# A decoder with two routed expert layers: a row buffer of sixteen, register reads in fours, and stores that take their places from the row buffer

**Profiler page.** One profiled execution on the slowest core, in us unless ns is written; L12 is line 12 of the kernel. 1 busy time (PEld: TensorE's weight loads), 2 busy tenths in 40 slices (PEclk: granted clock), 3 DMA queues, 4 the chain that ended last, 5 costly groups with the idle time before them and its releaser, 6 DMA issues.

```text
span 3307.4 us, 84910 instructions
## 1 busy us (share of the span) xinstructions
PE 2865.3 (87%) x27299; PEld 2275.2 (69%) x27299; DVE 2340.2 (71%) x6546; ACT 1826.0 (55%) x5345; POOL 1603.9 (48%) x1907
## 2 busy tenths in 40 slices
PE   4999979999999999976966999899996776399992
PEld 3666669999999999975754666566664444288871
DVE  6777756777777777777876665689996776455556
ACT  3555558787787787754642444455554332166661
POOL 2222243445545545435642333366664777677761
PEclk8999989999999999988986999899997778699996
DMA  7000000000000000023341000000002111333337
GB/s 213 15 10 13 10 9 6 6 13 15 14 13 15 14 13 12 13 65 83 93 129 39 1 0 0 22 23 22 22 17 72 53 52 56 84 99 99 99 97 276
DMA packets 183671, 157.74 MB, mean 48 GB/s; under 512 B 40944, under 2 KB 159168, under 8 KB 183232
## 3 DMA queue, kind: packets, MB, share of 16 engines
q1 hardware_dynamic: 158016, 101.54, 11.2%
q0 software_dynamic: 25344, 52.35, 4.8%
HBM read 89.79 MB, written 64.01 MB: 47 GB/s over the span
## 4 chain that ended last, share of the span: by engine, by line
PE 65%; DVE 12%; POOL 8%; issue 7%; DMA 4%; ACT 2%; SPq 1%; DVEq 1%; ACTq 0%; POOLq 0%
POOL moe_slots L1518 8%; PE PS L636 6%; PE PS L605 6%; PE PS L1719 6%; PE PS L1735 5%; PE PS L614 3%; PE PS L203 3%; PE PS L227 3%; PE PS L213 2%; PE PS L1727 2%; PE PS L178 2%; PE PS L941 2%; PE PS L593 2%; PE PS L971 2%; DMA moe_XS<-moe_slots 2%
## 5 line engine op out<-in xcount | busy, mean ns | idle before, releaser
L1812 POOL DMA_INDIRECT moe_results<-moe_Y,moe_target x408 | 393.2, 964 | 202.6 <-issue 90.8
L1518 POOL DMA_INDIRECT moe_slots<-moe_rows,moe_where x384 | 380.9, 992 | 156.0 <-issue 112.3
L689 ACT ACTIVATE cross_E<-PS,cross_neg_top 128x128 f32<-128x128 f32 x1024 | 361.0, 371 | 30.0 <-DVE cross_neg_top L749 28.9
L743 DVE TENSOR_REDUCE cross_top<-PS 128x4 f32<-128x512 f32 x256 | 176.8, 690 | 192.1 <-PE PS L605 190.6
L295 ACT ACTIVATE l_E<-l_E 128x512 f32<-128x512 f32 x256 | 161.6, 631 | 234.1 <-DVE l_E L358 232.5
L1719 PE MATMUL PS<-moe_expert_w,moe_xT 128*128 x816 | 290.6, 438 | 0.0
L636 PE MATMUL PS<-cross_B,cross_CT 128*128 128x128 f32 x2048 | 271.6, 276 | 12.2 <-DVE X L771 12.2
L636 PEld LDWEIGHTS PS<-cross_B,cross_CT 128*128 128x128 f32 x2048 | 260.4, 191 | 28.8 <-issue 13.8
L605 PE MATMUL PS<-cross_KVT,cross_QA 128*128 128x128 f32 x2048 | 271.3, 276 | 3.6 <-ACT cross_E L689 2.9
L454 POOL TENSOR_TENSOR l_K_own<-l_K,own 128x512 f32<-128x512 f32 x128 | 132.1, 1039 | 265.1 <-ACT l_K L285 183.8
L1735 PE MATMUL PS<-moe_expert_w,moe_HT 128*128 x1632 | 255.1, 279 | 0.1
(11 more groups left out here) (335 smaller groups left out, 8039.0 us busy)
## 6 DMA issues: line engine op xcount, KB each, us to landing
moe_XS<-moe_slots SPq DMA_DIRECT2D x408, 65.0 KB
moe_expert_w<-moe_results SPq DMA_DIRECT2D x16, 1024.0 KB, 9.8
moe_expert_w<-moe_results SPq DMA_DIRECT2D x16, 512.0 KB, 4.5
moe_results<-moe_Y,moe_target POOLq DMA_INDIRECT x408, 2.4
moe_slots<-moe_rows,moe_where POOLq DMA_INDIRECT x384, 2.3
craw<-in_ctx SPq DMA_DIRECT2D x32, 128.0 KB, 2.8
cross_C<-in_ctx SPq DMA_DIRECT2D x64, 64.0 KB, 2.3
l_cn<-in_ctx SPq DMA_DIRECT2D x16, 256.0 KB, 2.9
```

The source lines that it names most:

```text
L689: act.activation(E[:, u % E_RING, part], PS[:, S_BANK + u % 2, part], ACT.Exp, scale=SCALE, bias=neg_top[:, u % 2, p:p + 1], accum_out=tot ...
L743: dve.tensor_reduce(out=top[:, u % 2, :], in_=by_head(PS[:, S_BANK + u % 2, :]), axis=AX.X, op=ALU.max)\
L1518: pool.indirect_dma_start(out=rows_dram[:, :], out_offset=bass.IndirectOffsetOnAxis(ap=where[:, g % ROWS_RING, j, k:k + 1], axis=0), in_=r ...
L1812: pool.indirect_dma_start(out=y_dram[:, :], out_offset=bass.IndirectOffsetOnAxis(ap=target[:, x % Y_RING:x % Y_RING + 1], axis=0), in_=Y[: ...
```

**Starting point.**

| what | value |
|---|---|
| median of 3 runs | 3307.09 us (3301.55 to 3309.68) |
| the profiled execution: its own time | 3309.13 us |
| its span | 3307.4 us |
| PE busy | 2865.3 us (87%) |
| VectorE (DVE) busy | 2340.2 us (71%) |
| ScalarE (ACT) busy | 1826.0 us (55%) |
| POOL busy | 1603.9 us (48%) |
| stores of results (L1812) | 408, mean 964 ns, 393.2 us busy |
| loads of blocks (L1703) | 408 of 65.0 KB |
| copies of places (L1785) | 408, median 144 ns |
| first and last store of results | begun at 1520.4 and 3246.7 us |

**Computes.**

```python
# first: 8 experts, 2 per token, at most cap rows per expert
h = gelu(einsum('ecd,edf->ecf', buf, w1) + b1[:, None, :])        # f = 256
eo = einsum('ecf,efd->ecd', h, w2) + b2[:, None, :]
out = zeros_like(xf).at[st].add(eo_flat[slot] * w)                 # w: weight of the pick

# second: 16 experts, 4 per token, inner width 176
act = silu(einsum('th,eih->tei', x, gate_proj)) * einsum('th,eih->tei', x, up_proj)
y = einsum('tei,ehi,te->th', act, down_proj, combine_w)
```

**Modification.** Four things are changed in both expert layers. The row buffer has 16 places where it had 8. A load into it now waits for the store of the block that had its place, where it waited for that block's result and for the copy of its places. That copy, by VectorE into a tile `target`, is gone, with its semaphore: the indirect store takes the places from the row buffer. PE, SyncE and (first layer) VectorE read four table entries at once, every fourth block. Ahead of the loops, the one large store of spare rows goes first, before the wait for the tables, and the 8 or 16 stores whose address comes from a register have no check of bounds.

```diff
-    XS_RING, Y_RING, YL_RING, H_RING, FLIGHT, BODY, NTH = 8, 8, 4, 4, 4, 8, 34
+    XS_RING, Y_RING, YL_RING, H_RING, FLIGHT, BODY, NTH = 16, 8, 4, 4, 4, 8, 34
...
     def pads_sp(sp):
         sp.wait_ge(made, MADE)
+        sp.dma_start(rows_dram[SPARE:SPARE + E * 128, :].rearrange("(m p) f -> p m f", p=128), spare_row[:, :, :]).then_inc(padded, 16)
         sp.wait_ge(tables, PADS_AT)
         for e in range(E):
-            at = sp.value_load(pad_row[0:1, e:e + 1], min_val=e * REGION, max_val=e * REGION + TOKENS)
+            at = nc.values_load(pad_row[0:1, e:e + 1], engines=[mybir.EngineType.SP], min_val=e * REGION,
+                                max_val=e * REGION + TOKENS,
+                                skip_runtime_bounds_check_because="a region's first row plus a count of tokens")
             sp.dma_start(rows_dram[bass.ds(at, 128), :], spare_row[:, e, :]).then_inc(padded, 16)
-        sp.dma_start(rows_dram[SPARE:SPARE + E * 128, :].rearrange("(m p) f -> p m f", p=128), spare_row[:, :, :]).then_inc(padded, 16)
...
-    def load_sp(sp, b):
+    AT_ONCE = 4
+
+    def read_at(at, engine, table, b, last):
+        if b % AT_ONCE == 0 and exists(b):
+            values = nc.values_load_multi_w_load_instructions(table[0:1, b:b + AT_ONCE], engines=[engine],
+                                                              min_val=0, max_val=last,
+                                                              skip_runtime_bounds_check_because=TABLE_BOUND)[1]
+            at.update(zip(range(b, b + AT_ONCE), values))
+
+    def load_sp(sp, b, at):
         i, x = divmod(b, BODY)
         c = x % FLIGHT
         after(sp, block_loaded[c], 16 * (2 * i + x // FLIGHT))
-        after(sp, target_ready, b - XS_RING + 1)
-        after(sp, y_copied if gated else weighed, b - XS_RING + 1)
-        at = nc.values_load(row_at[0:1, b:b + 1], engines=[mybir.EngineType.SP], min_val=0, max_val=SPARE + (E - 1) * 128,
-                            skip_runtime_bounds_check_because="a region's first row plus 128 times the block's number in it")
-        sp.dma_start(XS[:, x % XS_RING, :], rows_dram[bass.ds(at, 128), :]).then_inc(block_loaded[c], 16)
+        after(sp, block_stored[c], 16 * ((b - XS_RING) // FLIGHT + 1))
+        sp.dma_start(XS[:, b % XS_RING, :], rows_dram[bass.ds(at, 128), :]).then_inc(block_loaded[c], 16)
...
-    def target_dve(dve, b):
+    def target_at(b):
+        return XS[:, b % XS_RING, PLACE:PLACE + 1].bitcast(INT32)
+
+    def y_dve(dve, b, at):
         x = b % BODY
         dve.wait_ge(y_ready, b + 1)
         y_free(dve, b)
-        dve.tensor_copy(target[:, x % Y_RING:x % Y_RING + 1], XS[:, x % XS_RING, PLACE:PLACE + 1].bitcast(INT32))\
-           .then_inc(target_ready, 1)
...
     def store_pool(pool, b):
...
         pool.wait_ge(y_copied if gated else weighed, b + 1)
-        pool.wait_ge(target_ready, b + 1)
         after(pool, block_stored[c], 16 * (2 * i + x // FLIGHT))
         pool.indirect_dma_start(
-            out=y_dram[:, :], out_offset=bass.IndirectOffsetOnAxis(ap=target[:, x % Y_RING:x % Y_RING + 1], axis=0),
+            out=y_dram[:, :], out_offset=bass.IndirectOffsetOnAxis(ap=target_at(b), axis=0),
             in_=Y[:, x % Y_RING, :], in_offset=None).then_inc(block_stored[c], 16)
...
-        at = {0: expert_at(mybir.EngineType.PE, weights_at, 0, STRIDE)}
+        at = {}
         for u in range(NB + DOWN):
+            read_at(at, mybir.EngineType.PE, weights_at, u, (E - 1) * STRIDE)
...
-            if u > 0 and exists(u):
-                at[u] = expert_at(mybir.EngineType.PE, weights_at, u, STRIDE)
```

More of the change, by code:

```diff
@@ L1231, in routed_experts @@
         normed = sem("normed")
-    bias = bias_at = expert_w = XS = xT = G = SG = SH = H = HT = Y = target = YL = bias_rows = None
+    bias = bias_at = expert_w = XS = xT = G = SG = SH = H = HT = Y = YL = bias_rows = None
     def allocate_blocks(block_mem):
         nonlocal mem
-        nonlocal bias, bias_at, expert_w, XS, xT, G, SG, SH, H, HT, Y, target, YL, bias_rows
+        nonlocal bias, bias_at, expert_w, XS, xT, G, SG, SH, H, HT, Y, YL, bias_rows
         mem = block_mem
@@ L1251, in allocate_blocks @@
         Y = sb("Y", [128, Y_RING, DIM])
-        target = sb("target", [128, Y_RING], INT32)
         YL = expert_w[:, 0:YL_RING * GROUP * K * DIM].rearrange("p (c t k) -> p c t k", c=YL_RING, t=GROUP)
@@ L1267, in routed_experts @@
     h_turned, hT_copied, y_ready, y_copied = sem("h_turned"), sem("hT_copied"), sem("y_ready"), sem("y_copied")
-    target_ready = sem("target_ready")
     yl_loaded = [sem(f"yl_loaded{c}") for c in range(YL_RING)]
@@ L1683, in pads_sp @@
         sp.wait_ge(made, MADE)
+        sp.dma_start(rows_dram[SPARE:SPARE + E * 128, :].rearrange("(m p) f -> p m f", p=128), spare_row[:, :, :]).then_inc(padded, 16)
         sp.wait_ge(tables, PADS_AT)
         for e in range(E):
-            at = sp.value_load(pad_row[0:1, e:e + 1], min_val=e * REGION, max_val=e * REGION + TOKENS)
+            at = nc.values_load(pad_row[0:1, e:e + 1], engines=[mybir.EngineType.SP], min_val=e * REGION,
+                                max_val=e * REGION + TOKENS,
+                                skip_runtime_bounds_check_because="a region's first row plus a count of tokens")
             sp.dma_start(rows_dram[bass.ds(at, 128), :], spare_row[:, e, :]).then_inc(padded, 16)
-        sp.dma_start(rows_dram[SPARE:SPARE + E * 128, :].rearrange("(m p) f -> p m f", p=128), spare_row[:, :, :]).then_inc(padded, 16)
     def exists(b):
         return 0 <= b < NB
-    def load_sp(sp, b):
+    AT_ONCE = 4
+    TABLE_BOUND = "made of counts of E - 1 comparisons and of the block's number"
+    def read_at(at, engine, table, b, last):
[5 more added lines that the diff above has]
+    def load_sp(sp, b, at):
         i, x = divmod(b, BODY)
@@ L1708, in turn_x_pe @@
         after(pe, x_copied, b - 1)
[L1709 to L1713, removed]
+        pe.transpose(PS[:, XT_BANK + x % 2, 0:128], XS[:, b % XS_RING, 0:DIM], st.ident[:, :]).then_inc(x_turned, 1)
     def gate_up_pe(pe, b, at):
@@ L1784, in target_dve @@
         y_free(dve, b)
-        dve.tensor_copy(target[:, x % Y_RING:x % Y_RING + 1], XS[:, x % XS_RING, PLACE:PLACE + 1].bitcast(INT32))\
-           .then_inc(target_ready, 1)
-    def y_dve(dve, b, at):
-        x = b % BODY
         dve.tensor_tensor(out=Y[:, x % Y_RING, :], in0=PS[:, Y_BANK + x % 2, 0:DIM],
@@ L1797, in y_act @@
         act.activation(Y[:, x % Y_RING, :], PS[:, Y_BANK + x % 2, 0:DIM], ACT.Copy,
-                       scale=XS[:, x % XS_RING, WEIGHT:ROW]).then_inc(y_copied, 1)
+                       scale=XS[:, b % XS_RING, WEIGHT:ROW]).then_inc(y_copied, 1)
     def weigh_act(act, b):
@@ L1802, in weigh_act @@
         act.wait_ge(y_copied, b + 1)
-        act.activation(Y[:, x % Y_RING, :], Y[:, x % Y_RING, :], ACT.Copy, scale=XS[:, x % XS_RING, WEIGHT:ROW])\
+        act.activation(Y[:, x % Y_RING, :], Y[:, x % Y_RING, :], ACT.Copy, scale=XS[:, b % XS_RING, WEIGHT:ROW])\
            .then_inc(weighed, 1)
@@ L1926, in dve @@
                 hT_dve(eng, u - TURN_H)
[L1927 to L1930, removed]
+            if exists(u - DOWN) and not gated:
+                y_dve(eng, u - DOWN, at.pop(u - DOWN))
             if exists(u - GU):
@@ L1935, in dve @@
                     bias_dve(eng, u - GU, at[u - GU])
-            if exists(u) and not gated:
-                at[u] = expert_at(mybir.EngineType.DVE, bias_at, u, 384)
+            if not gated:
+                read_at(at, mybir.EngineType.DVE, bias_at, u, (E - 1) * 384)
         for m in range(GROUPS):
@@ L1985, in sp @@
         eng.wait_ge(tables, TABLES)
+        at = {}
         for b in range(NB):
-            load_sp(eng, b)
+            read_at(at, mybir.EngineType.SP, row_at, b, SPARE + (E - 1) * 128)
+            load_sp(eng, b, at.pop(b))
         for c in range(FLIGHT):
```

**Predicted.** The prediction took POOL's pace, 0.96 us per indirect DMA plus 0.30 us of issue, as the first loop's remaining bound, and PE as the second's. Gains of 18 + 4 + 1 = 23 us took 3307 to 3284 us, range 3274 to 3302.

**Effect.** Faster: a run takes 0.78% less time than it did.

The changed kernel takes 3281.73 us (median of 4 runs, 3276.98 to 3283.93) against 3307.62 us before (median of 4 runs). The ratio is 0.9922 with a 95% interval of 0.9907 to 0.9936: 25.9 us, or 0.8%, faster. The profiled execution after took 3276.98 us and its span is 3275.2 us, so the spans of the two traces differ by 32.2 us. That is more than the medians do, and the stages tell why. Each number here is the difference of two start times in the traces: the last table entry, the first load of a block, the last store of results.

What follows compares the result with a forecast made beforehand.

Steps and rivals of the forecast that it cites:

- a sum of 18, 4 and 1 us: Gains claimed for the first loop's POOL waits, the first loop's head and the second loop: 23 us in all.
- falls on PE's path at times: First loop: a row load waits for the result eight blocks back, so its landing sometimes delays PE; PE stands 12.7 us.
- the first term: First loop: of 54.1 us in POOL's other 110 waits, about 21 us can go; 18 us counted.
- The discount of 3 us: First loop: about 21 us of POOL's waits could go, but only 18 us were counted.
- how much earlier the loads go: Row loads in the loops: with sixteen places, each goes about eight blocks earlier, its new wait being for an older store.
- The head of the first loop: Before the first loop's first load: the large spare-row store, issued first, lands in time; about 4 us gained.
- the last scatter: Head of the first loop: begun at 1501.8 us, it was to gate the first load once the large store went first.
- The second loop: PE busy 359.8 of 360 us, VectorE's copy off that path; 1 us counted, from the start of the loop.
- keeps it from being the next bound: First loop: VectorE loses 134 copies of 0.14 us, which was said to stop it becoming the next bound.
- a danger to PE's queue: Second loop: four reads in a row stall PE, 0.6 us per group, 41 us lost, ending at 3325 us; slower: chance 0.07.

**Why the prediction was right, and which steps of it missed.**

The forecast was 3284 us for the kernel that was measured at 3281.7 us (3307.6 us before), as a sum of 18, 4 and 1 us.

**Main cause.** In the first loop over blocks the load of a block was permitted too late. It had to wait until the result eight blocks back was weighed, and from there it took 0.5 us on SyncE and a median of 1.9 us to land, which was just in time. But about every tenth load took 2.8 to 3.4 us to land: one of them landed 3.8 us after its permission where PE was ready after 2.9 us and stood for 0.9 us. The larger row buffer permits the loads earlier. With the buffer of sixteen alone, and all else as before, the kernel took 3278.7 us, and the first loop 181.8 us instead of 203.6 us. With nine places in place of eight the first loop already took 185.4 us. The forecast said that the landing of a load "falls on PE's path at times", and that held. It did not say why only at times. The trace of the kernel before shows it in part: each of the eleven loads that kept PE waiting for more than 0.3 us was on its way when a 16 KB transfer began on the DMA queue that the profile calls instruction. No run took these transfers away.

**The size of the first term.** The forecast took POOL's pace as what is left: 0.96 us for an indirect DMA and 0.30 us of issue, so that about 21 us could go, of which 18 us were counted. The loop became 20.8 us shorter, and stores then began every 1.26 us. The discount of 3 us was not needed: nearly all that could go went, since the first and the last store of the loop came 172.1 us apart, where 135 steps of 1.26 us are 170.1 us.

**A step that missed: how much earlier the loads go.** The forecast had them go about eight blocks earlier. In the changed kernel a load was issued a median of 7.35 us before PE's turn for it, and 2.11 us in the kernel before: 5.2 us earlier, about four turns. With the buffer of sixteen alone it was 11.8 us, so 9.7 us earlier, nearly eight turns. The difference is the new wait for the store of the block that had the place. It cost nothing, as the row loads were no longer what PE waited for.

**The head of the first loop.** The forecast said that the large store of spare rows, issued first, would be landed in time and save 4 us. From the last table to the first load it was 5.22 us before and 0.87 us after, and 0.83 us with this part changed alone, so the term held. What gates the first load afterwards was named wrongly: the forecast had the last scatter there, but in the changed kernel that one began at 1499.9 us, and the chain of waits goes from the last table, begun at 1502.8 us, to SyncE.

**The second loop.** PE was busy 359.8 of 360 us there, so the forecast counted 1 us. The loop was 1.8 us shorter in the traces (381.35 to 379.58 us). But with only the stores of spare rows changed, which leaves this loop alone, it took 380.07 us. So no run shows a gain here that is more than the difference between one execution and another.

**Another step that missed: VectorE's copy.** The forecast said that the loss of 134 copies of 0.14 us "keeps it from being the next bound". With the copy put back into the changed kernel the first loop took 182.1 us instead of 182.7 us, and the kernel 3277.2 us. VectorE was not the next bound with the copy either, so that sentence named a use that the copy's going does not have. It cost the sum nothing, because no term hung on it.

**A part that the sum left out: the reads.** The forecast named reads of four only as a danger to PE's queue, 41 us if each group cost 0.6 us. A read of four takes 333 ns on PE's queue, one takes 302 ns, and with the reads of four alone the second loop took 380.2 us, so there was no stall. On the other hand, the reads alone shortened the first loop by 10.2 us. The gains overlap: the buffer alone gives 21.7 us, the reads alone 10.2 us, and the whole change 20.8 us. A likely reason is that both act on the same wait: the reads let SyncE issue a load 0.22 us after its permission where it was 0.54 us, and with the larger buffer PE no longer waits for loads at all. The sum came out without a term for the reads because it was bounded by POOL's pace; the forecast did not argue this, so that much was luck.

**What to carry to other kernels.**

A ring's depth is to be worked out in turns of the loop: from the event that frees a place to the landing of the next load against the time after which the consumer is ready for it. The slowest loads count and not the median: here the median was 2.4 us and would have fitted, while one load in ten took 3.4 to 4.0 us where PE was ready after 2.5 to 3.0 us. When a ring is short by less than a turn, one more place gives most of the gain. A place that is held longer, as by a store that reads from it, needs more: with eight places and such stores the first loop took 290.9 us.

Parts of a change need not add up (here 21.7 us and 10.2 us alone, 20.8 us together), and an instruction taken from an engine beside the path gave nothing: run each part alone before it gets credit. Work that depends on nothing, as a large store of constant rows, goes ahead of the waits and not behind them, since its landing (here 5.5 us) otherwise stands in front of what follows.

**What the runs showed of the hardware.**

A register read of four table entries cost little more than one of a single entry: 303 ns against 267 ns on SyncE's queue, 333 against 302 ns on PE's, 343 against 304 ns on VectorE's. The Trainium skill, page "DMA: Bandwidth & Descriptors", section "Latency and other measured facts", puts the floor of such a load at about 600 ns and says that the compiler unrolls it four times by default to amortize it. The four-fold form agrees with these rows in its sense; the floor does not, as every median here is near half of it, and the measurement decides.

The same 65 KB load of rows does not always take the same time. At the head of the first loop, with no stores of results under way, one took 1.9 us on the chain (start, us, what; the kernel before, then after):

```profile
1510.71 1.90 DMA moe_XS<-moe_slots
```

```profile
1504.25 1.88 DMA moe_XS<-moe_slots
```

Within the loop, beside a result store every 1.3 to 1.4 us, the median was 1.9 us as well, so a store beside it does not by itself make a load slow. The longest on the chain took 3.1 to 3.4 us, and loads of 3.2 us in the kernel before and 3.4 us after came even ahead of the loop's first store.

What goes with the slow loads is a 16 KB transfer on queue q8, called instruction by the profile. For the loads of blocks 20 to 129 of the first loop: before, all 12 that took over 2.6 us were on their way together with one, and the 85 that met none had a median of 1.87 us and took 2.33 us at most; after, it was all 14, and the 87 that met none took 2.52 us at most. Not every load that met one was slow (13 of 25 before were not), and no run shows what would happen without them.

The same section of the Trainium skill's page "DMA: Bandwidth & Descriptors" says that access to HBM takes 0.2 us on average and 2 us at high load; a rise of 1.2 to 1.5 us is within that, but no run here shows where in the transfer it arose.
